# A four-image attention and expert block on eight Trainium2 cores: values projected behind the attention sum, mirrored Gram blocks turned instead of computed

## The chip, the cores and the metric

The kernel runs on the eight NeuronCores of one Trainium2 chip. Each core handles four of the 32 images by itself; the cores exchange nothing. The metric is the device time of the slowest core, in microseconds (us).

## What is computed

Each image has 128 channels and 1024 positions, and every position is a token of 128 numbers.

```python
h = group_norm(x) * gn_w + gn_b                      # 32 groups of 4 channels
q, k, v = split(qkv_w @ h + qkv_b)
attn = softmax(q.T @ k / sqrt(128))                  # 1024 x 1024
t = tokens(x + proj_w @ (v @ attn.T) + proj_b)
xn = ln(t); u = xn / norm(xn)
w = softmax((u @ u.T) ** 2)                          # 1024 x 1024, the Gram matrix squared
t = t + w @ xn
z = ln(t)
shared = (silu(z @ sg) * (z @ su)) @ sd
p = softmax(z @ router); keep the two largest of 8
t = t + shared + sum_e p_e * (silu(z @ G_e) * (z @ U_e)) @ D_e
```

The square and the exponential act on each element of a symmetric matrix, so exp(gram²) is symmetric too.

## The kernel before, in words

A 1024x1024 matrix is worked on in eight row tiles of 128, called t. A product that has to be exact to nearly 32 bits is split into high and low parts and done as three matmuls (`three`, `three_wide`; in the rows the types fp32r); where both operands are plain 32-bit floats, one product is one matmul, which the profile counts as two instructions. PSUM is divided into three slots of 128x1024 (`slots`) and one sum of 128x1024 (`total`, in two halves). The table `USES` hands the slots to the steps in a fixed rotation; whoever fills a slot waits until the step three places ahead in the table has been read (`slot_read`).

Per image the steps are: group norm (`channel_moments`, `group_means`, `group_variance`, `group_rstd`, `group_scale`), its output `h_hi`, `h_lo` and the exact `h_full`; `queries` (query and key weights are folded into one matrix); `project_values`, which multiplies `h_full` by the folded value-and-projection matrix `vp` and which ScalarE copies out (`read_values`); `scores`, `row_max`, `exp0`; the exponentials turned, for image 0 by TensorE (`turn_weights`), for the others by VectorE in 32x32 blocks and DMAs (`transpose_blocks`, `move_blocks`); `attend`, which sums the values with them into `total`; `read_attended`; `turn_attended`, eight transposes that bring the sum from channel-major to token-major; `add_attended`, which divides by the softmax sum and adds the input tokens, to which GpSimd has added the bias (`bias_tokens`). Then a layer norm (`ln1_*`), the unit vectors (`cosine_*`), the second attention, which is `gram`, `exp1` (Square, then Exp in place with the row sum) and `context_tile`; and then the layer norm `ln2_*`, the router (`route`, `pick_experts`), the experts (`expert`, `gate_silu`, `gated`, `weigh`) and `down`. In the names of the profile `e` is `e0` or `e1`, `cos_hi` is `h_hi` for image 3, and `x` is `x1` or `x2`.

Each engine runs its list of calls in the order in which it is written out by hand, and each instruction waits only for semaphores. The four images overlap: TensorE goes from a gram tile of image 1 to a scores tile of image 3, and so on. A call that waits therefore holds up everything behind it on its engine. The lists of all five queues are part of what the change touches.

## Time and profile before

| | |
|---|---|
| median of 3 runs | 356.6 us (356.03 to 357.68) |
| the profiled execution, its own time | 354.35 us |
| its span on the slowest core (core 6) | 352.6 us |
| spans of the eight cores | 350.6 to 352.6 us |
| TensorE busy | 339.2 us of the span |
| VectorE, ScalarE, GpSimd busy | 227.5, 179.8, 58.4 us |

The span runs from the first to the last instruction of a core; 1.75 us of the execution's own time lie around it. Busy time of TensorE counts instructions in flight, which overlap in its pipeline, so a matmul's duration is longer than the time after which the next one starts.

### The profile page before, as it was taken

Reading aid. Unit: us, or ns where it says so; the run is one execution under the profiler, and the core shown is the slowest. Engines: PE = TensorE matmul, PEld = TensorE weight load, DVE = VectorE, ACT = ScalarE, POOL = GpSimd, SP = SyncE. Lnnn points to the kernel's source line nnn. Section 1 sums busy time; section 2 is a strip of 40 time slices with the busy share of each in tenths; the row PEclk is TensorE's granted clock in tenths of the full one; section 3 lists DMA queues with packets and bytes.
Section 4 is the critical chain, followed back from the end, with each engine's and each line's share of the span. In section 5 each row is a group of like instructions: output and inputs, shape, how many; then the busy total and the mean of one; then the engine's idle time right before and its main releaser. Section 6 shows DMA issues by size and latency. Waiting matters only on the chain.

```text
span 352.6 us, 6189 instructions; the slowest of 8 cores (350.6 to 352.6 us)
## 1 busy us (share of the span) xinstructions
PE 339.2 (96%) x2301; PEld 307.7 (87%) x2301; DVE 227.5 (65%) x595; ACT 179.8 (51%) x260; POOL 58.4 (17%) x56
## 2 busy tenths in 40 slices
PE   5799999999999999999999999999999999999996
PEld 4679989798898899988889999989899998988786
DVE  4475498989876696767929375754642635677644
ACT  2266763465876513335795331439965677125230
POOL 3200000330204250014320010022300100141050
PEclk9699999999999999999999999999999999999999
DMA  5510104555445253045054445066100000450292
GB/s 143 136 37 2 57 6 103 130 133 140 132 95 149 51 127 84 7 125 113 3 159 89 97 108 141 13 116 123 59 3 1 2 0 2 120 122 32 19 222 92
DMA packets 27630, 29.02 MB, mean 82 GB/s; under 512 B 7184, under 2 KB 20944, under 8 KB 27600
## 3 DMA queue, kind: packets, MB, share of 16 engines
q1 hardware_dynamic: 22912, 24.10, 28.2%
q10 hardware_dynamic: 4688, 4.53, 6.1%
q8 instruction: 18, 0.29, 0.4%
q14 instruction: 12, 0.10, 0.1%
HBM read 13.80 MB, written 2.23 MB: 45 GB/s over the span
## 4 chain that ended last, share of the span: by engine, by line
PE 79%; SPq 6%; DVE 4%; DMA 3%; issue 3%; ACT 3%; ACTq 1%; POOL 1%; DVEq 0%; POOLq 0%
PE total L899 13%; PE total L944 12%; PE total L1000 8%; PE slot L825 7%; PE slot L826 7%; PE slot L828 7%; SPq L349 6%; PE slot L819 5%; PE slot L821 5%; PE slot L820 5%; DMA proj_b_rows<-in_L_conv_proj_b 2%; PE total L996 2%; PE slot L909 2%; ACT e L558 1%; PE slot L966 1%
## 5 line engine op out<-in xcount | busy, mean ns | idle before, releaser
L899 PE MATMUL total<-e0T,values 128*128 128x128 f32 x512 | 61.2, 276 | 0.5 <-ACT values L538 0.5
L899 PEld LDWEIGHTS total<-e0T,values 128*128 128x128 f32 x512 | 59.9, 192 | 1.9 <-ACT values L538 0.6
L944 PEld LDWEIGHTS total<-x,e 128*128 128x128 f32 x512 | 59.7, 192 | 1.9 <-ACT e L584 0.8
L944 PE MATMUL total<-x,e 128*128 128x128 f32 x512 | 60.5, 275 | 0.6 <-ACT e L584 0.6
L1273 DVE TENSOR_REDUCE negmax<-slot 128x1 f32<-128x1024 f32 x32 | 38.9, 1220 | 17.2 <-PE slot L828 16.4
L558 ACT ACTIVATE e<-slot,negmax 128x1024 f32<-128x1024 f32 x32 | 35.5, 1112 | 24.4 <-DVE negmax L1273 15.6
L582 ACT ACTIVATE e<-slot 128x1024 f32<-128x1024 f32 x32 | 32.6, 1018 | 21.2 <-PE slot L828 20.3
L608 ACT ACTIVATE silu<-slot 128x512 f32<-128x512 f32 x32 | 19.1, 599 | 37.1 <-PE slot L821 34.8
L457 POOL TENSOR_TENSOR e0T<-e0T 128x512 f32<-128x512 f32 x16 | 20.7, 1317 | 101.6 <-DMA e0T<-combine_scratch 101.6
L1281 DVE STREAM_TRANSPOSE blocks<-e 128x1024 f32<-128x1024 f32 x24 | 29.5, 1232 | 8.5 <-DMA e0T<-blocks 7.5
L584 ACT ACTIVATE e<-e 128x1024 f32<-128x1024 f32 x32 | 33.9, 1060 | 0.9
L1352 DVE TENSOR_TENSOR e0T<-silu,slot 128x512 f32<-128x512 f32 x32 | 21.9, 684 | 18.6 <-ACT silu L608 18.4
L1000 PE MATMUL total<-routed_down,e0T 128*128 128x128 f32 x256 | 31.6, 275 | 0.0
L1000 PEld LDWEIGHTS total<-routed_down,e0T 128*128 128x128 f32 x256 | 30.6, 192 | 0.7
L825 PE MATMUL slot<-h_hi,u_hi 128*128 128x512 f32 x64 | 26.5, 415 | 0.7 <-DVE u_lo L1339 0.3
L826 PE MATMUL slot<-h_lo,u_hi 128*128 128x512 f32 x64 | 25.1, 393 | 0.0
L484 POOL TENSOR_TENSOR ln_pow<-ln_base,exponents 128x16 f32<-128x16 f32 x4 | 11.6, 2910 | 50.7 <-DVE ln_base L1516 50.7
L825 PE MATMUL slot<-cos_hi 128*128 128x512 f32 x48 | 20.0, 417 | 0.0
L828 PE MATMUL slot<-h_hi,u_lo 128*128 128x512 f32 x64 | 19.8, 391 | 0.0
L826 PE MATMUL slot<-cos_lo,cos_hi 128*128 128x512 f32 x48 | 18.8, 392 | 0.0
L464 POOL TENSOR_TENSOR imageT<-imageT,vp_bias_rows 128x1024 f32<-128x1024 f32 x4 | 9.6, 2388 | 44.0 <-DMA imageT<-in_x_tokens 39.6
L1314 DVE SCALAR_TENSOR_TENSOR tokens<-total,e_rrows,tokens 128x128 f32<-128x128 f32 x32 | 8.7, 341 | 11.4 <-PE total L944 11.4
(177 smaller groups left out, 595.9 us busy)
## 6 DMA issues: line engine op xcount, KB each, us to landing
e0T<-blocks SPq DMA_DIRECT2D x160, 64.0 KB, 2.0
e0T<-combine_scratch SPq DMA_DIRECT2D x24, 256.0 KB, 7.0
image<-in_x SPq DMA_DIRECT2D x8, 256.0 KB, 3.3
imageT<-in_x_tokens SPq DMA_DIRECT2D x4, 512.0 KB, 3.8
e0T<-blocks ACTq DMA_DIRECT2D x32, 64.0 KB, 2.1
out<-tokens SPq DMA_DIRECT2D x8, 256.0 KB, 2.0
e0T<-combine_scratch ACTq DMA_DIRECT2D x8, 256.0 KB, 5.3
e<-in_L_ffn_W_gate SPq DMA_DIRECT2D x1, 256.0 KB, 4.0
```

The costliest lines, as they stand in the source:

```text
L558: eng.activation(e0[:, t % 2, :], whole(slot), ACT.Exp, bias=negmax[:, t:t + 1], accum_out=den[:, t:t + 1]).then_inc(slot_read[slot], 1)
L582: eng.activation(e1[:, t, :], whole(slot), ACT.Square).then_inc(slot_read[slot], 1)
L584: eng.activation(e1[:, t, :], e1[:, t, :], ACT.Exp, accum_out=e1_rows[:, n % 2, t:t + 1])\
L825: eng.matmul(slots[slot][:, k, :], a_hi, b_hi[:, cols(k)], start=True, stop=False)
L826: eng.matmul(slots[slot][:, k, :], a_hi, b_lo[:, cols(k)], start=False, stop=False)
L828: last = eng.matmul(slots[slot][:, k, :], a_lo, b_hi[:, cols(k)], start=False, stop=True)
L899: last = eng.matmul(total[k][:, tile(j)].rearrange("p (a j) -> p a j", a=QUADS), values[:, m, :], exps[:, m], start=(m == 0), stop=(m == T ...
L944: last = eng.matmul(total[k][:, tile(j)], e1[:, t, tile(i)], x1[n % 2][:, t, :], start=(t == 0 and j == 0), stop=(t == T - 1 and j == TK - ...
L1000: last = eng.matmul(total[k][:, tile(j)], hidden[:, q, tile(k * TK + j)], routed_down[:, q, :], start=False, stop=(q == Q - 1 and j == TK ...
L1273: eng.tensor_reduce(negmax[:, t:t + 1], whole(slot), AX.X, ALU.max, negate=True).then_inc(max_done, 1)
L1281: eng.transpose(blocks[:, pair % 2, :, half, :].rearrange("p c (m j) -> p m c j", j=32), e0[:, t % 2, :].rearrange("p (m c i) -> p m c i", ...
L1352: eng.tensor_tensor(hidden[:, q, cols(k)], silu[:, slot, :], slots[slot][:, 1, :], ALU.mult)\
```

## The change

Three things change, and with them the hand-written orders.

**Values.** `project_values` and `read_values` go. `attend` sums the raw input tokens (`imageT`) instead of projected values. The scale of the group norm and the matrix `vp` are put behind the sum: ScalarE scales `vp` once per image (`scale_values`), and `project_attended` multiplies the attended sum by it where `turn_attended` transposed it, so the result is token-major without a transpose. The shift of the group norm gives the same row for all tokens: one matmul (`project_shift`), one VectorE instruction (`read_shift`), and `bias_tokens` adds it, now into a buffer `skip` of its own. `imageT` gets two buffers.

**Gram.** Row tiles t are paired. Left of the pair's diagonal block (0, 2, 4 or 6 blocks of 128 columns, `MIRRORED`) nothing is multiplied: TensorE transposes the finished exponentials of the earlier tiles into the slot, and waits for them (`e1_done`) ahead of the transposes. `exp1` copies these columns with their row sum, and squares and exponentiates only the rest; the two row sums are added in `invert_rows`.

**Orders.** All lists are rearranged, and the table `USES` with them. The first loads on SyncE's queue are in a new order, and `pad_shared` moves from the head of VectorE's list into image 1.

```diff
+MIRRORED = [0, 0, 2, 2, 4, 4, 6, 6]
...
-        values = sb("values", [P, T, C])
         attended = sb("attended", [P, N])
-        imageT = sb("imageT", [P, T, C])
+        imageT = [sb(f"imageT{i}", [P, T, C]) for i in range(2)]
+        skip = sb("skip", [P, T, C])
+        vp_scaled = sb("vp_scaled", [P, BATCH, C])
+        shift_rows = sb("shift_rows", [P, C])
...
             def load_tokens(n):
-                if n > 0:
-                    slot, before = place(n - 1, "attended")
-                    eng.wait_ge(slot_read[slot], before + 1)
-                eng.dma_start(imageT[:, :, :], x_tokens[n]).then_inc(tokens_loaded, 16)
+                if n > 1:
+                    eng.wait_ge(total_filled[K - 1], SUM_PLACE["attended", n - 2] + 1)
+                    eng.wait_ge(tokens_biased, n - 1)
...
             load_image(0)
             load_group()
+            load_image(1)
             load_tokens(0)
-            load_image(1)
             load_experts()
             load_image(2)
-            move_blocks(1, 0, 1)
...
             def bias_tokens(n):
-                eng.wait_ge(tokens_loaded, 16 * (n + 1))
-                slot, before = place(0, "fold_values")
+                eng.wait_ge(tokens_loaded[n % 2], 16 * (n // 2 + 1))
+                slot, before = place(n, "shift")
                 eng.wait_ge(slot_read[slot], before + 1)
-                eng.tensor_tensor(imageT[:, :, :], imageT[:, :, :],
-                                  vp_bias_rows[:, :].unsqueeze(1).broadcast_to([P, T, C]), ALU.add)\
+                if n > 0:
+                    slot, before = place(n - 1, "attended")
+                    eng.wait_ge(slot_read[slot], before + 1)
+                eng.tensor_tensor(skip[:, :, :], imageT[n % 2][:, :, :],
+                                  shift_rows[:, :].unsqueeze(1).broadcast_to([P, T, C]), ALU.add)\
                    .then_inc(tokens_biased, 1)
...
+                own = slice(MIRRORED[t] * P, N)
+                if MIRRORED[t] > 0:
+                    turned = slice(0, MIRRORED[t] * P)
+                    eng.activation(e1[:, t, turned], whole(slot)[:, turned], ACT.Copy,
+                                   accum_out=e1_rows[:, n % 2, 1, t:t + 1])
+                eng.activation(e1[:, t, own], whole(slot)[:, own], ACT.Square).then_inc(slot_read[slot], 1)
                 eng.wait_ge(slot_read[slot], before + 1)
-                eng.activation(e1[:, t, :], e1[:, t, :], ACT.Exp, accum_out=e1_rows[:, n % 2, t:t + 1])\
+                eng.activation(e1[:, t, own], e1[:, t, own], ACT.Exp, accum_out=e1_rows[:, n % 2, 0, t:t + 1])\
...
-            def read_values(n):
-                slot, before = place(n, "value")
-                eng.wait_ge(slot_filled[slot], before + 1)
-                copy(values[:, :, :].rearrange("p t c -> p (t c)"), whole(slot)).then_inc(slot_read[slot], 1)
+            def scale_values(n):
+                eng.wait_ge(gn_step, GN_STEPS * (n + 1))
+                if n == 0:
+                    slot, before = place(0, "fold_values")
+                    eng.wait_ge(slot_read[slot], before + 1)
+                eng.activation(vp_scaled[:, n, :], vp[:, :], ACT.Copy, scale=gn_scale[:, 0:1]).then_inc(vp_scaled_done, 1)
...
-            def project_values(n):
+            def project_shift(n):
+                eng.wait_ge(gn_step, GN_STEPS * (n + 1))
                 if n == 0:
                     fold, folds = place(0, "fold_values")
                     eng.wait_ge(slot_read[fold], folds + 1)
-                slot = fill(n, "value")
-                for t in range(T):
-                    last = eng.matmul(slots[slot][:, t // TK, tile(t % TK)], h_full[:, tile(t)], vp[:, :],
-                                      start=True, stop=True)
-                last.then_inc(slot_filled[slot], 1)
+                slot = fill(n, "shift")
+                eng.matmul(slots[slot][:, 0, 0:C], gn_shift[:, 0:1].broadcast_to([P, P]), vp[:, :], start=True, stop=True)\
+                   .then_inc(slot_filled[slot], 1)
 
...
-                    value, values_before = place(n, "value")
-                    eng.wait_ge(slot_read[value], values_before + 1)
+                    eng.wait_ge(tokens_loaded[n % 2], 16 * (n // 2 + 1))
...
-                    last = eng.matmul(total[k][:, tile(j)].rearrange("p (a j) -> p a j", a=QUADS), values[:, m, :], exps[:, m],
+                    last = eng.matmul(total[k][:, tile(j)].rearrange("p (a j) -> p a j", a=QUADS), imageT[n % 2][:, m, :],
+                                      exps[:, m],
...
-            def turn_attended(n, k):
+            def project_attended(n, k):
+                if k == 0:
+                    eng.wait_ge(vp_scaled_done, n + 1)
                 eng.wait_ge(total_read[k], SUM_PLACE["attended", n] + 1)
                 slot = fill(n, "attended")
                 for j in range(TK):
                     t = k * TK + j
-                    last = eng.transpose(slots[slot][:, k, tile(j)], attended[:, tile(t)], ident[:, :])
-                last.then_inc(attended_turned if k == 0 else slot_filled[slot], 1)
+                    last = eng.matmul(slots[slot][:, k, tile(j)], attended[:, tile(t)], vp_scaled[:, n, :],
+                                      start=True, stop=True)
+                last.then_inc(attended_projected if k == 0 else slot_filled[slot], 1)
 
...
-                three_wide(slot, hi[:, tile(t)], lo[:, tile(t)], hi, lo).then_inc(slot_filled[slot], 1)
+                own = MIRRORED[t] * P
+                parts = [(k, max(own - k * CHUNK, 0)) for k in range(K) if own < (k + 1) * CHUNK]
+                for k, left in parts:
+                    dst, part = slots[slot][:, k, left:], slice(k * CHUNK + left, (k + 1) * CHUNK)
+                    eng.matmul(dst, hi[:, tile(t)], hi[:, part], start=True, stop=False)
+                    eng.matmul(dst, hi[:, tile(t)], lo[:, part], start=False, stop=False)
+                for k, left in parts:
+                    dst, part = slots[slot][:, k, left:], slice(k * CHUNK + left, (k + 1) * CHUNK)
+                    last = eng.matmul(dst, lo[:, tile(t)], hi[:, part], start=False, stop=True)
+                if MIRRORED[t] > 0:
+                    eng.wait_ge(e1_done, n * T + MIRRORED[t])
+                for i in range(MIRRORED[t]):
+                    last = eng.transpose(slots[slot][:, i // TK, tile(i % TK)], e1[:, i, tile(t)], ident[:, :])
...
+            def clear_mirror_sums():
+                eng.memset(e1_rows[:, :, 1, :], 0.0).then_inc(sums_cleared, 1)
...
+            def read_shift(n):
+                slot, before = place(n, "shift")
+                eng.wait_ge(slot_filled[slot], before + 1)
+                if n > 0:
+                    eng.wait_ge(tokens_biased, n)
+                eng.tensor_tensor(shift_rows[:, :], slots[slot][:, 0, 0:C], vp_bias_rows[:, :], ALU.add)\
...
-                eng.reciprocal(e1_rrows[:, :], e1_rows[:, n % 2, :]).then_inc(rrows_done, 1)
+                eng.tensor_tensor(e1_sums[:, :], e1_rows[:, n % 2, 0, :], e1_rows[:, n % 2, 1, :], ALU.add)\
+                   .then_inc(rows_summed, 1)
+                eng.wait_ge(rows_summed, n + 1)
```

At the head of TensorE's list stood (`total<-ident` is the warm-up, `slot<-e` the two folds, `gn_sums` the group means, `h_hi,qk_hi` the first queries):

```order
L1008 MATMUL total<-ident 128x128 x9
L853 MATMUL slot<-gn_sums,group_mean 128x2
L836 MATMUL slot<-e 128x128
L837 MATMUL slot<-bias_q,e 128x1
L838 MATMUL slot<-ident,e 128x128
L844 MATMUL slot<-e 128x128
L845 MATMUL slot<-e,bias_v 128x128
L1008 MATMUL total<-ident 128x128 x3
L819 MATMUL slot<-h_hi,qk_hi 128x512
L820 MATMUL slot<-h_lo,qk_hi 128x512
L821 MATMUL slot<-h_hi,qk_lo 128x512
```
and now stands:

```order
L1040 MATMUL total<-ident 128x128 x12
L853 MATMUL slot<-e 128x128
L854 MATMUL slot<-bias_q,e 128x1
L855 MATMUL slot<-ident,e 128x128
L870 MATMUL slot<-gn_sums,group_mean 128x2
L861 MATMUL slot<-e 128x128
L862 MATMUL slot<-e,bias_v 128x128
L836 MATMUL slot<-h_hi,qk_hi 128x512
L837 MATMUL slot<-h_lo,qk_hi 128x512
L838 MATMUL slot<-h_hi,qk_lo 128x512
```
The three warm-ups that lay between the folds and the queries are ahead of everything, the group means stand behind the first fold, and behind the queries come the scores at once, where the values stood.

VectorE, the same place (the group norm of image 0), before:

```order
L1459 COPY gn_group<-slot 128x2
L1461 SCALAR_TENSOR_TENSOR gn_negvar<-gn_group 128x1
L1464 TENSOR_SCALAR gn_var<-gn_negvar 128x1
L1472 TENSOR_TENSOR gn_scale<-gn_rstd,gnw 128x1
L1474 TENSOR_TENSOR gn_mscale<-gn_group,gn_scale 128x1
L1476 TENSOR_TENSOR gn_shift<-gnb,gn_mscale 128x1
L1243 SCALAR_TENSOR_TENSOR qk_lo<-slot,qk_hi 128x128
L1482 TENSOR_SCALAR h_full<-image,gn_scale,gn_shift 128x512 x2
L1488 TENSOR_TENSOR h_lo<-h_full,h_hi 128x512 x2
```
and now:

```order
L1503 COPY gn_group<-slot 128x2
L1505 SCALAR_TENSOR_TENSOR gn_negvar<-gn_group 128x1
L1508 TENSOR_SCALAR gn_var<-gn_negvar 128x1
L1286 COPY vp<-slot 128x128
L1287 TENSOR_TENSOR vp_bias_rows<-slot,proj_b_rows 128x128
L1516 TENSOR_TENSOR gn_scale<-gn_rstd,gnw 128x1
L1518 TENSOR_TENSOR gn_mscale<-gn_group,gn_scale 128x1
L1520 TENSOR_TENSOR gn_shift<-gnb,gn_mscale 128x1
L1279 SCALAR_TENSOR_TENSOR qk_lo<-slot,qk_hi 128x128
```
The reading of the folded value matrix (`vp`, `vp_bias_rows`), which waits for the second fold, has moved ahead of the group norm's scale.

TensorE in image 3's gram matrix, before: tile 3, then context tiles 0 and 1 (`total<-x1,e1`), then tile 4:

```order
L825 MATMUL slot2<-h_hi 128x512
L826 MATMUL slot2<-h_lo,h_hi 128x512
L825 MATMUL slot2<-h_hi 128x512
L826 MATMUL slot2<-h_lo,h_hi 128x512
L828 MATMUL slot2<-h_hi,h_lo 128x512 x2
L944 MATMUL total0<-x1_1,e1 128x128 x4
L944 MATMUL total1<-x1_1,e1 128x128 x4
L944 MATMUL total0<-x1_1,e1 128x128 x4
L944 MATMUL total1<-x1_1,e1 128x128 x4
L825 MATMUL slot0<-h_hi 128x512
L826 MATMUL slot0<-h_lo,h_hi 128x512
```
and now tile 3 from its second matmul on, context tile 0, tile 4:

```order
L957 MATMUL slot2<-h_lo,h_hi 128x256
L956 MATMUL slot2<-h_hi 128x512
L957 MATMUL slot2<-h_lo,h_hi 128x512
L960 MATMUL slot2<-h_hi,h_lo 128x256
L960 MATMUL slot2<-h_hi,h_lo 128x512
L964 MATMUL slot2<-ident,e1 128x128 x2
L976 MATMUL total0<-x1_1,e1 128x128 x4
L976 MATMUL total1<-x1_1,e1 128x128 x4
L956 MATMUL slot0<-h_hi 128x512
L957 MATMUL slot0<-h_lo,h_hi 128x512
L960 MATMUL slot0<-h_hi,h_lo 128x512
L964 MATMUL slot0<-ident,e1 128x128 x4
```
Six matmuls of 512 columns have become three of 512, three of 256 and two transposes in tile 3, and three of 512 and four transposes in tile 4; one context tile stands between the two, where there were two.

## Rows read from the trace of the kernel before

**Rows 1.** The page: the span and its first part

```profile
span 352.6 us, 6189 instructions; the slowest of 8 cores (350.6 to 352.6 us)
PE 339.2 (96%) x2301; PEld 307.7 (87%) x2301; DVE 227.5 (65%) x595; ACT 179.8 (51%) x260; POOL 58.4 (17%) x56
```

**Rows 2.** PE's waits over the span: us in total, times, longest

```profile
PE slot L844 <- DMA proj_b_rows<-in_L_conv_proj_b: 3.2, 1, 3.2
PE slot L966 <- DVE x_lo L1333: 1.2, 2, 0.6
PE total L899 <- ACT values L538: 0.5, 1, 0.5
```

**Rows 3.** The chain in order of time: start us, us, engine, tile, line, instructions

```profile
25.80 1.78 PE slot L909 x16
27.57 1.79 PE total L899 x16
154.72 1.78 PE slot L872 x16
```

**Rows 4.** Timeline of PE: start us, us; gram tiles 2, 3 (image 3) begin

```profile
276.44 0.40 PE L825 MATMUL slot<-h_hi 128*128 128x512 f32 x1
277.81 0.39 PE L825 MATMUL slot<-h_hi 128*128 128x512 f32 x1
```

**Rows 5.** Timeline of PE: two of the router's 16-column matmuls

```profile
217.77 0.26 PE L968 MATMUL slot<-router_high,x_lo 128*128 128x16 f32 x1
217.88 0.26 PE L966 MATMUL slot<-router_parts,x_hi 128*128 128x16 f32 x1
```

**Rows 6.** A group of PE instructions: busy us, mean ns, idle

```profile
L909 PE MATMUL slot<-ident,e 128*128 128x128 f32 x64 | 8.1, 274 | 0.0
```

**Rows 7.** Timeline of the start of the program, engines as named

```profile
3.28 3.81 PE L1008 MATMUL total<-ident 128*128 128x128 f32 x18 [3.28 <-POOL group_mean L449]
6.93 0.28 PE L853 MATMUL slot<-gn_sums,group_mean 128*128 128x2 f32 x2
10.29 1.32 DVE L1488 TENSOR_TENSOR h_lo<-h_full,h_hi 128x512 fp32r<-128x512 f32 x2
13.14 0.77 PE L819 MATMUL slot<-h_hi,qk_hi 128*128 128x512 f32 x1
15.84 2.40 PE L872 MATMUL slot<-vp,h_full 128*128 128x128 f32 x16
18.57 0.50 PE L825 MATMUL slot<-h_hi,u_hi 128*128 128x512 f32 x1 [0.33 <-DVE u_lo L1339]
```

**Rows 8.** Stages of cores 6 and 5; granted clock third last

```profile
10.00:13.00 3.00, 1.99 (x9) 2.02 (x10) 2.09 (x5) 0.81 (x2) 0.13 (x1) 0.50 0.09 22
...
216.00:219.40 3.40, 3.40 (x17) 3.30 (x16) 2.67 (x14) 1.54 (x2) 0.00 (x0) 0.50 0.14 31
```

**Rows 9.** Groups of ACT instructions: busy us, mean ns of one

```profile
L582 ACT ACTIVATE e<-slot 128x1024 f32<-128x1024 f32 x32 | 32.6, 1018 | 21.2 <-PE slot L828 20.3 <-issue 0.8
L584 ACT ACTIVATE e<-e 128x1024 f32<-128x1024 f32 x32 | 33.9, 1060 | 0.9
L584 ACT ACTIVATION_READ_ACCUMULATOR e<-e 128x1 f32 x32 | 5.9, 186 | 0.0
L538 ACT ACTIVATE cos_hi<-slot 128x512 fp32r<-128x512 f32 x6 | 3.4, 596 | 9.9 <-PE slot L924 9.9
```

**Rows 10.** Timeline of ACT: a table load, and two exp1 tiles begin

```profile
250.28 1.28 ACT L584 ACT_TABLE_LOAD   x1
...
276.69 1.03 ACT L582 ACTIVATE e<-slot 128x1024 f32<-128x1024 f32 x1 [6.32 <-PE slot L828]
...
278.81 1.00 ACT L582 ACTIVATE e<-slot 128x1024 f32<-128x1024 f32 x1
```

**Rows 11.** Stages of core 6: PE, PEld, DVE, ACT, POOL busy us (instructions), clock

```profile
60.00:80.00 20.00, 19.29 (x133) 17.07 (x132) 17.84 (x48) 9.39 (x14) 6.16 (x4) 1.00 0.58 134
...
240.00:260.00 20.00, 20.00 (x125) 17.76 (x124) 12.94 (x45) 19.23 (x26) 4.59 (x3) 1.00 0.26 62
```

More of the change, by code:

```diff
@@ L684, in _ @@
             read_turned(4)
+            scale_values(1)
             exp0(0, 7)
@@ L708, in _ @@
             move_blocks(1, 3, 1)
+            exp0(2, 0)
+            exp0(2, 1)
             read_attended(1, 0)
-            for i in range(0, 3):
-                exp0(2, i)
+            exp0(2, 2)
             exp1(0, 1)
@@ L1022, in _ @@
             turn_weights(1)
+            project_shift(0)
+            attend(0, 0)
             turn_weights(2)
-            attend(0, 0)
+            turn_weights(3)
+            scores(0, 4)
             group_means(1)
-            turn_weights(3)
-            for i in range(4, 7):
-                scores(0, i)
+            scores(0, 5)
             attend(0, 1)
+            scores(0, 6)
             turn_weights(4)
@@ L1120, in _ @@
             gram(1, 1)
-            down(0, 0, 3)
             scores(3, 3)
             down(0, 1, 0)
-            for i in range(2, 5):
-                gram(1, i)
+            gram(1, 2)
+            gram(1, 3)
+            down(0, 0, 3)
+            for i in range(1, 4):
+                down(0, 1, i)
+            gram(1, 4)
+            gram(1, 5)
+            for i in range(0, 3):
+                context_tile(1, i)
             scores(3, 4)
-            down(0, 1, 1)
-            gram(1, 5)
@@ L1158, in _ @@
-            expert(1, 0, 0)
-            turn_attended(3, 1)
-            for i in range(1, 4):
+            project_attended(3, 0)
+            project_attended(3, 1)
+            for i in range(0, 4):
                 expert(1, 0, i)
@@ L1208, in _ @@
                 expert(2, 0, i)
-            for i in range(0, 3):
-                expert(2, 1, i)
+            expert(2, 1, 0)
+            expert(2, 1, 1)
             down(2, 0, 0)
+            expert(2, 1, 2)
             expert(2, 1, 3)
@@ L1217, in _ @@
             down(2, 0, 3)
+            down(2, 1, 0)
             shared(3)
-            for i in range(0, 4):
+            for i in range(1, 4):
                 down(2, 1, i)
@@ L1223, in _ @@
                 expert(3, 0, i)
-            for i in range(0, 3):
+            for i in range(0, 4):
                 expert(3, 1, i)
-            down(3, 0, 0)
-            expert(3, 1, 3)
-            for i in range(1, 4):
+            for i in range(0, 4):
                 down(3, 0, i)
```

430 lines of the change are left out of this document (218 added, 212 removed).

## The prediction

> **What bounds the kernel now.** I read the page first: TensorE is busy 96% of the span, VectorE 65%, ScalarE 51% [rows 1]. So the time is TensorE's list of work plus what it waits. The waits of TensorE come next: after the start the longest is 0.6 us, and those that I use are three: 3.2 us for the last small load at the start, 1.2 us for the low part of the second layer norm in two places, 0.5 us for the copied values [rows 2]. The chain in order of time then gives the price of whole calls, and the timeline the step from one matmul to the next. For a pipelined engine that step is the cost, and the duration is not. Last, the stages: from 60 to 80 us VectorE works 17.84 of 20 us, from 240 to 260 us ScalarE 19.23 of 20 [rows 11]. There another engine is close behind TensorE, and work taken off TensorE alone need not show.
>
> **Prices on TensorE.** Sixteen instructions of 32-bit floats, that is eight products, take 1.79 us, 0.22 a product [rows 3]. Sixteen transposes take 1.78 us, 0.11 each [rows 3]. A gram tile of six 512-column matmuls takes 277.81 - 276.44 = 1.37 us, 0.23 a matmul [rows 4]. A 256-column matmul of that kind is not in the trace. Matmuls of 16 columns start every 0.11 us [rows 5], so it costs 0.11 at least; it costs 0.23 at most. I take half of 0.23, 0.115, since the price of the wide one is mostly its columns, and keep both ends.
>
> **Terms on TensorE.**
> 1. Values. Four calls of 1.78 us go [rows 3]. The first stands between the queries and the first scores, where TensorE would otherwise wait for the query's low part [rows 7], so it gives nothing. Three give 5.3, and the 0.5 us wait for their copy goes too [rows 2]: -5.8 us.
> 2. Eight transposes per image (0.88) become eight products (1.79): +0.9 each, +3.6 us.
> 3. The shift: one product per image, 4 x 0.22 = +0.9 us.
> 4. Gram. Tiles 0 and 1 stay. Tiles 2 and 3 now cost 3 x 0.23 + 3 x 0.115 + 2 x 0.11 = 1.25 and give 0.12 each. Tiles 4 and 5 cost 0.69 + 0.44 = 1.13 and give 0.24. Tiles 6 and 7 cost 0.345 + 0.66 = 1.01 and give 0.36. Per image 2 x 0.72 = 1.44, in all -5.8 us. If 256 columns cost as much as 512, the 48 such matmuls add 5.5 us and the term is -0.3.
>
> Sum of the work: -7.1 us.
>
> **One price against a rule.** All instructions of the transposes' group have a mean duration of 274 ns [rows 6], and yet 16 of them take 1.78 us [rows 3]: they overlap. The Trainium skill (TensorE: Matmul & The Clock Gate, Part 4: PE-mode transpose) gives about 275 ns for a transpose within a kernel (of bf16 data). That agrees with the duration in the trace. If the duration were the cost, 96 transposes at 0.274 instead of 0.11 would add 15.8 us to term 4, and the change would lose; this is the last rival below.
>
> **The start.** Before, the group means start at 6.93, the low parts of h come 3.4 us later, the queries start at 13.14 behind the second fold and the warm-ups, and the first scores at 18.57, of which the last 2.7 us are the high and low part of the query with the values in their shadow [rows 7]. Now twelve warm-ups and a fold stand ahead of the group means. Eighteen warm-up instructions took 3.6 us, 0.2 each [rows 7]; six more are 1.2, or 0.7 at the full clock, and the fold's five add about 0.5. So the group means come at about 8.1 to 8.7. The 512 KB of tokens now queue behind image 1, which waits for h; they no longer compete with the last small load, so the second fold should not be late, and VectorE's read of it should fit beside the reciprocal root on GpSimd. The queries can start some 4.1 us after the group means (3.4, and half of the 1.32 us of h_lo), at 12.2 to 12.8. That is 0.3 to 0.9 earlier than before. Against it stands the clock. With TensorE idle after the folds the granted clock was 0.50, the lower of its two levels (1.2 GHz), from 10 to 13 us [rows 8]. Now the idle time ahead of the queries is about 3 us, and another 2.7 us behind them has no work at all, where the values ran. At half clock the queries and the first three scores tiles cost up to 1.4 us each on top. I take +1.0 us, between -1 and +3.
>
> **New waits.** A mirrored tile ties TensorE to ScalarE: its transposes need the Exp of the tile before the pair, and everything behind them on TensorE's list stands still. `exp1` of a whole tile takes 2.1 us (278.81 - 276.69) [rows 10]. Of a mirrored one it takes a copy, a Square and an Exp over fewer columns and one more accumulator read. From 1018 ns at 1024 columns and 596 at 512 a column costs 0.82 ns and an instruction 174 ns [rows 9]. Tile 2 then costs 0.38 + 0.19 + 0.80 + 0.85 + 0.1 = 2.3 us, tiles 4 and 5 about 2.1, tiles 6 and 7 1.9. ScalarE as a whole gains 0.3 us per image and no more. Where much other work lies between pairs nothing waits. The tight places are three.
> - Image 3, tile 4. From the start of context tile 7 of image 2, TensorE works 1.79 + 1.26 + 1.26 + 1.79 + 0.69 = 6.8 us to the transposes. ScalarE has tile 1 (2.1, ends at 2.3), waits until tile 2 is filled at 3.05, and then needs 2 x 2.3 us: 7.8. Wait 1.0 to 1.1 us.
> - Image 2, tile 4. Two `down` calls (0.9 each) and 0.69 lie behind tile 3, 2.5 us against 2.4 of exp1. An ScalarE table load of 1.28 us in tile 2 [rows 10], in the stage where ScalarE is full [rows 11], decides it: 0.3 us.
> - Image 0, tile 4, and image 1, tile 4: 4.8 and 4.3 us of cover, 0.2 us together.
>
> Together +1.5 us. On the other side, in images 0 and 1 more work now lies between `turn_normed2` and `route`; in image 1, where one of the two waits of 0.6 us is, it becomes 3.6 us: -0.6 us.
>
> Costed at nothing: four more 128x128 reads and the moved `pad_shared` on VectorE, under ScalarE's 0.6 us for a read of 512 columns each [rows 9]; they lie beside TensorE's work, but in the stage at 60 us, where VectorE is 89% busy, they are bare if it falls behind, about 1 us. The scaling of `vp` on ScalarE and the second token buffer are free for the same reason.
>
> **Sum.** -7.1 + 1.0 + 1.5 - 0.6 = -5.2 us against the profiled execution's own 354.35. The median of the runs is 2.25 us above that; I move it by the same amount: 356.6 - 5.2 = 351.4 us.
>
> **Rivals.** About 0.5% (1.8 us) is what a measurement of this kernel can tell from no change.
> - *All of it shows.* The start comes out a us shorter and the waits on the Exp are covered: -7.1 - 0.6 - 1.0 = -8.7, 347.9 us. For it: the listed waits are all 1 us or less, and before hardly any wait is left after the start [rows 2]. Against: ScalarE's full stage.
> - *Another engine takes most of it.* VectorE's 89% stage becomes the bound (its work grows by about 1 us there), and `exp1` runs late in two or three more pairs at 0.7 us each: -5.2 + 3 = -2.2, about 354.4 us.
> - *The clock.* On core 5 the granted clock was 0.50 from 216 to 219.4 us [rows 8], directly behind the transposes, the wait and the narrow matmuls of image 1's `turn_normed2` and `route`; half of 3.4 us was lost. The mirrored tiles bring more stretches of transposes. One such stretch more on the slowest core is +1.7: 353.1 us; two 354.8.
> - *256 columns cost like 512.* +5.5: 356.9 us, no change. Nothing in the trace speaks for it.
> - *Slower: TensorE in lockstep with exp1.* Eight pairs have less than about 5 us of cover behind them (tile 4 in every image, tile 2 in images 1 to 3, tile 6 in image 2). If ScalarE is one tile (2.2 us) later than I reckon at six of them, 6 x 2.2 less a slack of 0.8 each is 8.4 us, and the time 359.8. It decides once the further waits pass 5.2 + 1.8 = 7.0 us, 0.9 a pair. For it: ScalarE's 19.23 of 20 us; against: before, context tiles wait on the same Exp and lose 0.6 us at most in one place.
> - *Transposes cost their duration of 0.274 us*: 351.4 + 15.8 = 367 us. The row of sixteen in 1.78 us speaks against it.
>
> **How the numbers follow.** Chances: my forecast 0.45 (its own range 349.5 to 353.5), all of it 0.17, another engine 0.17, the clock 0.08, 256 like 512 0.03, lockstep 0.08, transposes 0.02. Faster by over 0.5% means under 354.8: the first two, two thirds of the third and nearly all of the clock, 0.80. Within 0.5%: the rest of the third and the clock, the 256 columns, 0.11. Slower 0.09. The range of 8 in 10 runs from 346.5, a us below "all of it" for a start that is better still, to 356.0.
>
> **What would show it.** Right: the six matmuls of a tile 4 replaced by three and four transposes that together take 1.13 us; the step behind a 256-column matmul 0.11 to 0.12 us; TensorE busy 7 us less; a wait of TensorE's transposes on the Exp near 1 us in image 3 and sums of such waits under 2.5 us; first scores between 17.5 and 20 us. Wrong: 0.2 us steps behind 256 columns; waits on the Exp of more than 5 us in all; waits of `attend` or the queries on VectorE between 60 and 130 us; the first scores behind 21 us; the lower clock level in the gram stages.

## The result, and the profile after

The changed kernel takes 364.45 us (median of 4 runs, 362.42 to 365.97) against 356.44 for the kernel before on the same chip: 1.022 times as long, interval 1.017 to 1.026. The forecast was 351.4, and its range ended at 356.0. In some executions the cores of one die run at a lower granted clock, whatever the kernel; these are left out of the medians and ratios below. The page of the changed kernel (core 4, the slowest; columns as in [rows 1]) and its chain that ended last (shares of the span by engine, then by line; SPq is SyncE issuing DMAs):

```profile
span 362.1 us, 6306 instructions; the slowest of 8 cores (355.9 to 362.1 us)
PE 337.5 (93%) x2325; PEld 306.3 (85%) x2325; DVE 232.1 (64%) x604; ACT 173.6 (48%) x310; POOL 58.0 (16%) x56
...
PE 51%; SPq 19%; DVE 14%; issue 8%; DMA 3%; POOL 2%; ACT 2%; POOLq 0%; DVEq 0%
SPq L356 18%; PE total L914 8%; PE total L976 6%; PE total L1032 6%; PE slot L842 3%; PE slot L843 3%; PE slot L845 3%; DMA e0T<-blocks 3%; PE slot L836 2%; DVE blocks L1325 2%; PE slot L838 2%; PE slot L837 2%; PE slot L956 2%; DVE tokens L1358 2%; PE slot L957 2%
```

The chain of the kernel before, by engine, was:

```profile
PE 79%; SPq 6%; DVE 4%; DMA 3%; issue 3%; ACT 3%; ACTq 1%; POOL 1%; DVEq 0%; POOLq 0%
```

TensorE is busy 1.7 us less than in [rows 1], yet the span is 9.5 us longer, so waits came in. And 18% of the chain lies in SyncE's issue of the turned blocks (`move_blocks`, L356), where it was 6%; the prediction never mentions this queue. The share says where the chain runs and not what was lost: `old_ops_new_orders` below is as slow, with 4% in SyncE's issues. TensorE's waits of the changed kernel (us in total, times, longest), which answer to [rows 2]:

```profile
PE total L914 <- DMA e0T<-blocks: 3.6, 3, 2.5
...
PE slot L836 <- DVE h_lo L1532: 2.8, 1, 2.8
PE slot L842 <- DVE u_lo L1383: 2.5, 1, 2.5
PE total L914 <- issue: 2.2, 1, 2.2
PE slot L987 <- DVE normed L1538: 2.2, 2, 2.0
...
PE slot L836 <- DVE e0T L1396: 1.0, 1, 1.0
...
PE slot L964 <- ACT e L600: 0.6, 1, 0.6
```

`attend` waits for blocks, the start for VectorE twice, `turn_normed2` for the normalised tokens ("issue" is a wait for which the profile names nothing; the one of 2.2 us is ahead of `attend(3,0)`). The wait that was to be feared, transposes behind the Exp (L964), is 0.6 us. Three stages of the same core (length, busy us of PE, PEld, DVE, ACT, POOL, then the granted clock, DMA share, GB/s), as in [rows 8]:

```profile
11.60:21.80 10.20, 6.32 (x14) 4.57 (x15) 3.61 (x7) 2.46 (x4) 0.00 (x0) 0.50 0.70 151
71.00:76.00 5.00, 2.64 (x20) 2.31 (x18) 4.25 (x17) 0.23 (x1) 1.36 (x2) 1.00 0.73 165
76.40:79.80 3.40, 3.40 (x18) 3.40 (x18) 2.60 (x4) 0.61 (x1) 2.65 (x3) 0.50 0.44 97
```

In the start, with its waits, TensorE has the lower of its two levels (0.50, 1.2 GHz) for 10.2 us. [rows 8] cut 3 us out of a stretch that was 6.9 us long on the slowest core before:

```profile
9.90:16.80 6.90, 5.79 (x21) 5.24 (x22) 2.19 (x6) 1.63 (x3) 2.36 (x1) 0.51 0.55 147
```

Over the eight cores that first stretch is 0 to 6.9 us before and 3.5 to 10.3 us now. A second one, of 3.4 us, follows the wait for image 1's blocks. The queue of these blocks, before and after (start us, us, instructions; timeline of SyncE):

```profile
53.88 21.29 SPq L349 DMA_DIRECT2D e0T<-blocks  x32
```

```profile
57.35 23.22 SPq L356 DMA_DIRECT2D e0T<-blocks  x33
```

It starts 3.5 us later, and one issue takes 0.67 us before and 0.70 after. Sixteen issues make up a pair of tiles, some from ScalarE, so what starts late stays late: `attend(1,2)` starts at 76.18 instead of 71.84.

**The account.** For every kernel I took each call on TensorE from its start to the next call's start, and split it. Its *own* time is its instructions at the steps of full clock that the traces show (0.231 us for 512 columns, 0.115 for 256, 0.112 for an instruction of a 128-column product, 0.109 for a transpose, for which [rows 3] give 0.111). The rest is *lost*, to waits or half clock. Medians over the 8 cores, by stage: I up to scores(0,3), II to queries(2) (image 1's blocks), III to attend(3,1), IV to turn_combine(2) (Gram tiles of images 2 and 3), V the end. The account is of the one profiled execution; the times are medians in us, with the kernel before beside it on the same chip. Between chips compare the ratios, since the kernel before itself takes 355.9 to 357.5.

| kernel | time / before | own | I | II | III | IV | V | lost |
|---|---|---|---|---|---|---|---|---|
| before | 356.4 | 331.2 | 7.3 | 1.5 | 0.8 | 1.0 | 1.8 | 13.1 |
| after | 364.5 / 356.4 | 322.5 | 11.4 | 6.5 | 3.3 | 2.2 | 5.8 | 28.8 |
| both_old_order | 362.3 / 356.7 | 322.5 | 9.8 | 2.4 | 7.4 | 8.6 | 1.8 | 29.9 |
| values_only | 358.3 / 356.7 | 328.6 | 9.3 | 2.4 | 1.1 | 2.9 | 1.8 | 17.3 |
| gram_only | 363.3 / 356.7 | 325.1 | 7.5 | 1.7 | 6.9 | 9.9 | 1.8 | 27.0 |
| new_old_start | 360.2 / 356.7 | 322.5 | 10.8 | 3.7 | 3.4 | 2.2 | 6.1 | 26.4 |
| old_ops_new_orders | 365.2 / 357.3 | 331.2 | 8.8 | 3.5 | 2.9 | 1.9 | 5.8 | 23.1 |
| gram_spread | 358.2 / 357.3 | 325.1 | 7.9 | 1.6 | 5.2 | 4.8 | 3.0 | 21.4 |
| both_spread | 358.3 / 357.3 | 322.5 | 10.3 | 1.9 | 4.9 | 4.3 | 1.8 | 23.7 |
| new_mended | 361.7 / 357.5 | 322.5 | 10.9 | 2.6 | 8.2 | 2.7 | 4.5 | 28.7 |
| new_tail | 363.5 / 357.5 | 322.5 | 11.3 | 6.7 | 3.3 | 2.2 | 4.5 | 27.8 |
| new_image1 | 365.1 / 357.5 | 322.5 | 12.4 | 5.9 | 3.8 | 2.2 | 5.6 | 30.4 |
| new_mended_sync | 356.2 / 355.9 | 322.5 | 10.5 | 2.5 | 2.8 | 2.2 | 4.5 | 22.0 |
| gram_spread_2 | 356.5 / 355.9 | 325.1 | 7.5 | 1.6 | 5.1 | 3.6 | 2.7 | 19.3 |
| before_new_start | 357.6 / 355.9 | 331.2 | 9.0 | 3.0 | 0.8 | 2.6 | 1.9 | 16.6 |
| both_spread_warm11 | 358.3 / 355.9 | 324.9 | 6.9 | 2.6 | 5.8 | 4.0 | 1.9 | 21.4 |
| new_mended_shift | 355.3 / 356.0 | 322.5 | 9.9 | 3.0 | 4.6 | 2.2 | 4.6 | 23.9 |
| new_mended_all | 355.3 / 356.0 | 324.9 | 6.1 | 2.8 | 3.0 | 2.2 | 4.3 | 18.0 |
| gram_mended | 365.0 / 357.5 | 325.1 | 8.1 | 1.6 | 11.3 | 3.2 | 3.1 | 28.0 |

So 8.7 us of work were saved and 15.7 lost. Of the 15.7 about 4 are slow matmuls: what the steps in the stretches of the lower level take over the full-clock step adds up to 5.5 us in the median core, against 1.4 before. The rest is waits. (The slowest core loses some 1 to 4 us more than the median one, as half-clock stretches fall unevenly; that is why small gains in the table may not show in the time.)

### The profile page after: what moved, and what is told of

Same layout as the page of the kernel before. It is cut to its first block, busy times and chain, and to the rows that moved or that the text cites. A ratio compares the mean times of both kernels' runs of the same rounds, so it can differ in the third digit from the quotient of the medians.

```text
span 362.1 us, 6306 instructions; the slowest of 8 cores (355.9 to 362.1 us)
## 1 busy us (share of the span) xinstructions
PE 337.5 (93%) x2325; PEld 306.3 (85%) x2325; DVE 232.1 (64%) x604; ACT 173.6 (48%) x310; POOL 58.0 (16%) x56
## 3 DMA queue, kind: packets, MB, share of 16 engines
q1 hardware_dynamic: 22912, 24.10, 27.8%
## 4 chain that ended last, share of the span: by engine, by line
PE 51%; SPq 19%; DVE 14%; issue 8%; DMA 3%; POOL 2%; ACT 2%; POOLq 0%; DVEq 0%
SPq L356 18%; PE total L914 8%; PE total L976 6%; PE total L1032 6%; PE slot L842 3%; PE slot L843 3%; PE slot L845 3%; DMA e0T<-blocks 3%; PE slot L836 2%; DVE blocks L1325 2%; PE slot L838 2%; PE slot L837 2%; PE slot L956 2%; DVE tokens L1358 2%; PE slot L957 2%
## 5 line engine op out<-in xcount | busy, mean ns | idle before, releaser
L914 PE MATMUL total<-e0T,imageT 128*128 128x128 f32 x512 | 62.7, 280 | 5.9 <-DMA e0T<-blocks 3.6
L914 PEld LDWEIGHTS total<-e0T,imageT 128*128 128x128 f32 x512 | 61.0, 196 | 7.7 <-issue 4.0
L1032 PE MATMUL total<-routed_down,e0T 128*128 128x128 f32 x256 | 32.6, 281 | 1.1 <-POOL e0T L463 1.1
L842 PE MATMUL slot<-h_hi,u_hi 128*128 128x512 f32 x64 | 27.6, 432 | 2.8 <-DVE u_lo L1383 2.5
L598 ACT ACTIVATE e<-slot 128x1024 f32<-128x1024 f32 (+3 forms) x32 | 22.4, 699 | 6.9 <-PE slot L960 6.9
L600 ACT ACTIVATE e<-e 128x1024 f32<-128x1024 f32 (+3 forms) x32 | 23.6, 738 | 0.9
L473 POOL TENSOR_TENSOR skip<-imageT,shift_rows 128x1024 f32<-128x1024 f32 x4 | 9.5, 2378 | 66.1 <-DVE tokens L1345 47.6
L1403 DVE TENSOR_TENSOR e0T<-e0T 128x512 f32<-128x512 f32 x16 | 13.3, 851 | 7.2 <-DMA e0T<-combine_scratch 7.1
L596 ACT ACTIVATE e<-slot 128x256 f32<-128x256 f32 (+2 forms) x24 | 14.2, 591 | 7.4 <-PE slot L964 7.3
L500 POOL TENSOR_TENSOR ln_rstd<-ln_base,exponents 128x8 f32<-128x8 f32 x4 | 6.6, 1640 | 68.9 <-DVE ln_base L1591 68.9
```

The costliest lines, as they stand in the source:

```text
L598: eng.activation(e1[:, t, own], whole(slot)[:, own], ACT.Square).then_inc(slot_read[slot], 1)
L600: eng.activation(e1[:, t, own], e1[:, t, own], ACT.Exp, accum_out=e1_rows[:, n % 2, 0, t:t + 1])\
L842: eng.matmul(slots[slot][:, k, :], a_hi, b_hi[:, cols(k)], start=True, stop=False)
L914: last = eng.matmul(total[k][:, tile(j)].rearrange("p (a j) -> p a j", a=QUADS), imageT[n % 2][:, m, :], exps[:, m], start=(m == 0), stop= ...
L1032: last = eng.matmul(total[k][:, tile(j)], hidden[:, q, tile(k * TK + j)], routed_down[:, q, :], start=False, stop=(q == Q - 1 and j == TK ...
```

## The experiments

### Parts and orders taken apart

Of the new operations each part alone, and both, stand in the lists of before; `new_old_start` is the changed kernel with the start of before.

```
 both_old_order: all lists and USES as before, with
-project_values(n)  read_values(n)   turn_attended(n,k)
+project_shift(n)   scale_values(n)  project_attended(n,k)
 values_only:    as both_old_order, with
-MIRRORED = [0, 0, 2, 2, 4, 4, 6, 6]
+MIRRORED = [0, 0, 0, 0, 0, 0, 0, 0]
 gram_only:      the kernel before, with the new gram, exp1, invert_rows
 new_old_start:  after, with the start of before on all engines; of it, TensorE's list:
-            warm_up(2) warm_up(1) fold_queries() group_means(0) fold_values()
+            group_means(0) fold_queries() fold_values() warm_up(2) warm_up(1)
```

> All new operations (raw tokens summed and projected behind, scaled weights, shift row, mirrored Gram blocks), but every engine's list and the slots in the order of the kernel before; the shift product, its read and the loads of tokens stand where the value product, its read and the loads stood. Theory 'orders' (the operations save what was forecast, the new places of work lose it again): 348 to 352 us. Theory 'blocks chain' (VectorE's transposes, the issue queue of the turned blocks and their landing were already as late as TensorE, so that TensorE's saving comes back as waits whatever the order): 354 to 358 us, with waits of attend for the blocks of images 1 and 3 of 3 us or more. Theory 'operations' (one of the new operations costs more than its rows say): 360 us or more.

> The part on the values alone, in the orders of before; the Gram tiles are whole (no block is taken over from the mirrored tile; the row sums are added to a cleared zero row, one small addition more per image). Forecast for this part: values -5.8, project +3.6, shift +0.9, so -1.3, with the start -0.5 to -2: 354.5 to 356 us by 'orders'. 'Blocks chain': 355.5 to 357.5, as the saving of image 1 ahead of attend(1,2) is lost. 'Operations': above 358.

> The part on the Gram tiles alone (mirrored blocks turned by TensorE, row sums in two halves), in the orders and with the values of before. Forecast: -5.8 with waits on Exp of +1 to +1.5: 351 to 352.5 us by 'orders'. 'Blocks chain': image 0's Gram tiles lie behind attend(1,2), so that it keeps their saving; of image 1's tiles, ahead of attend(3,0), 1.5 us are lost: 352.5 to 354.5. 'Operations' (the turned blocks wait for the exponentials of the tile before): 357 or more.

> The changed kernel, with the start of before: group_means(0) ahead of the weight products, 3 warm-up products behind them, the weight row read ahead of query_lo(0), the padding cleared at the head of VectorE's list, load_tokens(0) ahead of load_image(1). Theory 'late start' (the start and the padding make the chain of image 1's blocks late by 2.5 us, and pauses bring the clock down): -3 to -6, so 358.5 to 361.5 us. Theory 'orders' (loss spread over all images): -0.5 to -2, 362.5 to 364.

Measured ratios to before: both_old_order 1.016 (1.010 to 1.022), values_only 1.004 (1.001 to 1.007), gram_only 1.018 (1.013 to 1.023), new_old_start 1.009 (1.006 to 1.012). "Orders" falls as the only cause: in the old orders the Gram part alone costs 6.4 us. "Late start" holds: with the start of before the changed kernel gets 4.6 us of its 7.7 back (1.022 to 1.009), and in the account most of it in stage II (6.5 to 3.7). TensorE's wait in gram_only, and what it looks like at gram(2,6) (timeline: start us, us):

```profile
PE slot L956 <- ACT e L595: 9.0, 6, 2.4
```

```profile
259.66 0.28 PE L949 MATMUL slot<-cos_lo,cos_hi 128*128 128x256 f32 x1
259.77 0.28 PE L952 MATMUL slot<-cos_hi,cos_lo 128*128 128x256 f32 x1
...
261.08 0.59 ACT L593 ACTIVATE e<-slot 128x512 f32<-128x512 f32 x1
...
261.70 0.63 ACT L595 ACTIVATE e<-e 128x512 f32<-128x512 f32 x1
262.23 0.19 ACT L595 ACTIVATION_READ_ACCUMULATOR e<-e 128x1 f32 x1
262.47 1.16 PE L956 MATMUL slot<-ident,e 128*128 128x128 f32 x6 [2.42 <-ACT e L595]
```

The products of the tile are done, the transposes need e1 of the tile before, and TensorE stands 2.42 us with all its list behind it. This is the lockstep rival's mechanism, but under the old orders. In the new ones the same line waits 0.6 us. The step from one 256-column matmul to the next is 0.11 us. values_only shows that the values part saves 2.6 us of work and loses 4.2, of which 2 in stage I. Its time, 358.3, is over the 354.5 to 357.5 that the first two theories allowed, though no operation costs more than its rows say.

### The new orders on the old operations

```
 old_ops_new_orders: the kernel before, all lists as in after, with
-project_shift(n)   scale_values(n)  project_attended(n,k)  read_shift(n)
+project_values(n)  read_values(n)   turn_attended(n,k)
```

> The operations of before (value product, whole Gram tiles) in the orders of the changed kernel on all engines; the value product, its read, the loads of tokens and bias_tokens(3) stand where they stood before. If the new orders themselves lose time (turned blocks of images 1 and 3 late, VectorE's normalise2(3) behind weigh): 359 to 363 us. If they only lose with the new operations: 355 to 358.

It takes 1.024 (1.021 to 1.027) of before: the orders alone, the new start with them, lose 7.8 us with not one operation changed, more than the 359 to 363 us that were expected. Its waits are those of the changed kernel:

```profile
PE slot L846 <- DVE h_lo L1542: 2.8, 1, 2.8
PE slot L982 <- DVE normed L1548: 2.8, 2, 2.2
PE total L926 <- DMA e0T<-blocks: 2.7, 2, 2.5
PE slot L846 <- DVE e0T L1406: 1.4, 1, 1.4
```

### Other work between dependent Gram tiles

```
 gram_spread / both_spread: gram_only / both_old_order, with (TensorE)
-gram(0,6) scores(2,6)                 +scores(2,6) gram(0,6)
-gram(1,3) gram(1,4)                   +gram(1,3) down(0,0,3) down(0,1,1) gram(1,4)
-gram(2,3) down(1,1,3) gram(2,4)       +gram(2,3) down(1,1,2) down(1,1,3) gram(2,4)   (and expert(1,1,3) a place earlier)
-gram(2,5) gram(2,6)                   +gram(2,5) context_tile(2,0) context_tile(2,1) gram(2,6)
-gram(3,1) gram(3,2)                   +gram(3,1) context_tile(2,6) context_tile(2,7) gram(3,2)
```

> The Gram part alone, with the same work put between dependent tiles; values, shift and start as before. 'Wait for Exp': gram_only (363.5) less 9 to 10, so 353 to 355 us. 'Cost by themselves': 359 or more.

> All new operations in the orders of before (as both_old_order, 363.0 us), but with other work put between a Gram tile and the next one that turns its blocks: scores(2,6) between gram(0,5) and gram(0,6); two down tiles between gram(1,3) and gram(1,4); two between gram(2,3) and gram(2,4), two context tiles between gram(2,5) and gram(2,6); two between gram(3,1) and gram(3,2). Theory 'wait for Exp' (TensorE, in its fixed order, stands at the first turned block until the Exp of the tile before has ended: some 11 us at seven places of both_old_order): 352 to 355 us. Theory 'turned blocks cost by themselves' (contention of the added work on ScalarE and TensorE): 359 to 363.

Both come to 1.004 (1.001 to 1.007): by the ratios 5.1 us of the 6.4 and 4.3 of the 5.7 are won back without touching an operation, less than expected, since 1.2 us stayed at gram(1,4) and a new wait of 1.2 us for normed2(2) opened. gram_spread_2 fills those two:

> gram_spread (358.2 us), with a third down tile between gram(1,3) and gram(1,4), and context_tile(3,2) ahead of turn_normed2(2), context_tile(3,3) behind it, so that it no longer waits 1.2 us for normed2(2). 'Wait for what TensorE now comes to early': 1.5 to 2.4 us less, 355.8 to 356.7, a tie with before or 0.3% faster. Rival (each wait that is filled opens another of the same size behind it): 357.5 to 358.5.

1.001 (0.998 to 1.004), a tie; stage IV falls from 4.8 to 3.6.

### Start and clock

before_new_start has the start of the changed kernel alone; in the other two TensorE fills its wait with dummies.

```
 both_spread_warm / both_spread_warm11: both_spread, with
+warm_up(18) / +warm_up(11)          (behind project_shift(0))
```

> The kernel before, with only the start of the changed one: weight products ahead of group_means(0), all warm-up products first, the weight row read ahead of group_scale(0), load_tokens(0) behind load_image(1), padding cleared behind row_max(1,0). Theory 'late start': first scores about 1 us late, and image 1's blocks late too, so attend(1,2) waits 1 us or more: 358.5 to 361 us. Rival 'slack absorbs it': 356.5 to 357.8.

> both_spread with 18 dummy products of 128 columns (ident by ident, into a sum not yet in use) behind project_shift(0), where TensorE otherwise idles 2.5 us for u_lo. Theory 'cover' (the value product of image 0 had stood in that wait, so that its saving is nil, and the idle time brings the first scores to half clock): 1 to 2 us less than both_spread. Theory 'clock elsewhere': same within 0.5 us.

> both_spread (358.3 us; its first scores ran at half clock behind a wait of 2.5 us) with 11 dummy products of 128 columns (2.5 us by the 224 ns apiece seen with 18 of them) in that wait instead of none; 18 were 1.5 us too many. Theory 'idle time brings the clock down': the half clock behind it goes, 356.8 to 357.5 us. Rival (it comes back at a later pause): 358 to 360.

before_new_start is 1.004 (1.002 to 1.006), 1.4 us: between the two theories. Stage I loses 1.7 and stage II 1.5 more, so image 1's blocks have hardly slack. both_spread_warm settles nothing: its four executions took 358.3, 359.3, 363.9 and 364.1 us, and its 18 dummies (4 us at 0.112 an instruction) are longer than the wait of 2.5. With 11, the rows of the first scores (both_spread's, then this one's; PE, core 0):

```profile
15.62 0.79 PE L872 MATMUL slot<-h_hi,u_hi 128*128 128x512 f32 x1 [2.31 <-DVE u_lo L1439]
16.21 0.63 PE L873 MATMUL slot<-h_lo,u_hi 128*128 128x512 f32 x1
16.64 0.63 PE L872 MATMUL slot<-h_hi,u_hi 128*128 128x512 f32 x1
```

```profile
14.68 2.62 PE L1070 MATMUL total<-ident 128*128 128x128 f32 x22
17.15 0.50 PE L872 MATMUL slot<-h_hi,u_hi 128*128 128x512 f32 x1
17.49 0.40 PE L873 MATMUL slot<-h_lo,u_hi 128*128 128x512 f32 x1
17.72 0.39 PE L872 MATMUL slot<-h_hi,u_hi 128*128 128x512 f32 x1
```

Matmuls start 0.43 us apart after the idle wait, 0.23 after the filled one. Over the cores: in both_spread six of eight have the lower level (0.50) during the first scores, in both_spread_warm11 none; on core 6 of both_spread it stayed away with the same idle wait of 2.30 us. Yet the ratio to before is 1.006 (1.004 to 1.009), not less than both_spread's: of the 3.4 us less lost in stage I, 2.4 are the dummies' own work, and II and III lose 1.6 more.

### Mending the changed kernel

new_tail and new_image1 mend one place each; new_mended takes the orders of before up to queries(2), the new ones behind it on TensorE, ScalarE and GpSimd, SyncE's whole list as before, and VectorE's end as before.

```
 new_tail (VectorE), among others
-weigh(2,1,0) weigh(2,1,1) normalise2(3)
+normalise2(3) weigh(2,1,0) weigh(2,1,1)
 new_mended_sync (SyncE), against new_mended, among others
-store_result(0,0) move_blocks(3,0,3) move_blocks(3,0,0) move_blocks(3,0,2) ...
+move_blocks(3,0,1) move_blocks(3,0,2) move_blocks(3,0,3) move_blocks(3,1,0) store_result(0,0) ...
```

> The changed kernel, with VectorE's list from invert_rows(3) on as before (normalise2(3) ahead of weigh(2,1,0); ln2_variance(3) behind the gated tiles). Theory 'VectorE's order at the end' (turn_normed2(3) waits 2.2 us and expert(2,1,0) 1.0 us longer by it): 360.5 to 362 us. Rival (they wait for the loads of the combine rows all the same): 363.5 to 365.

> The changed kernel with its new start, but the lists of VectorE (padding at its head), ScalarE and SyncE for image 1 in the order of before. Theory 'order of the moves' (the turned blocks come late by the order of transposes and moves): the wait at attend(1,2) of 2.9 us and the half clock behind it of 1.4 us go, 360 to 361.5 us. Theory 'late start' (the moves start 2.5 us late with the start and their queue does not catch up): 363 to 365 us, the wait stays above 2 us.

> All new operations. Orders of before up to queries(2) on every engine (start, VectorE's transposes and the moves of image 1's blocks), the new orders behind it, where they keep work between dependent Gram tiles; SyncE's list as before, and VectorE's list of image 3 (from invert_rows(3) on) as before, with normalise2(3) ahead of weigh(2,1,0). Theory 'two places of order' (the new orders lose by the late blocks of image 1 and by VectorE's order at image 3's end, some 5 and 3 us over the cores, and the mirrored tiles need the new order): 353 to 357 us. Theory 'spread loss' (it isn't those places): above 360.

> The same mix of orders with the Gram part alone; the value product stays, as it stands in TensorE's wait for u_lo. TensorE's own work is 2.6 us more than in new_mended, the waits up to the first scores about 3 us less. 'Two places of order': 351.5 to 355.5 us, faster than both kernels. 'Spread loss': above 358.

> new_mended, with SyncE's list from image 2's moves on as in the changed kernel (new_mended had the list of before there, and attend(3,0) waited 5.5 us and ran at half clock for 1.8 more). Theory 'the lists must match' (SyncE takes its waits in order; with VectorE's new order of image 3's transposes the old order of moves stands still at a pair that isn't ready): the wait falls back to about 2 us, 355.5 to 358 us. Rival (the blocks of image 3 are late by VectorE's work itself): 360 or more.

new_tail: 1.017 (1.011 to 1.022), by the ratios 1.9 us less than the changed kernel, within overlapping intervals, and 1.3 in stage V, with the wait for normed2(3) at 1.0 instead of 2.0 us; less than expected. new_image1: 1.023 (1.017 to 1.029), no gain. The wait at `attend(1,2)` is gone, but TensorE now waits ahead of it for ScalarE (window 55 to 75 us; then ScalarE, 56 to 74 us). ScalarE's list is also in order, and four moves of blocks, 2.80 us, stand directly ahead of an exp0 before which ScalarE idles 3.73 us; TensorE waits for that exp0 until 70.69:

```profile
PE slot L867 <- ACT e L568: 1.6, 1, 1.6
PE slot L960 <- ACT attended L548: 1.0, 1, 1.0
```

```profile
66.53 2.80 ACTq L685 DMA_DIRECT2D e0T<-blocks  x4
69.43 1.11 ACT L568 ACTIVATE e<-slot,negmax 128x1024 f32<-128x1024 f32 x1 [3.73 <-issue]
```

So this order of the moves does not mend the late start. new_mended: 1.012 (1.005 to 1.019), with its loss moved to `attend(3,0)`: 5.4 us of wait, then half clock. TensorE's wait there in new_mended, and in new_mended_sync (window 190 to 225 us):

```profile
PE total L943 <- issue: 5.4, 1, 5.4
```

```profile
PE total L943 <- issue: 2.0, 1, 2.0
```

SyncE's queue in new_mended, and in new_mended_sync, which differs in SyncE's list alone (from image 2's moves on):

```profile
181.67 0.35 SPq L340 DMA_DIRECT2D out<-tokens  x1
182.20 31.44 SPq L354 DMA_DIRECT2D e0T<-blocks  x44
```

```profile
175.69 10.43 SPq L354 DMA_DIRECT2D e0T<-blocks  x16
186.17 0.57 SPq L340 DMA_DIRECT2D out<-tokens  x1
186.90 12.10 SPq L354 DMA_DIRECT2D e0T<-blocks  x16
```

In the first the store of image 0's result stands at the head, as it does in the kernel before. The new order of TensorE and VectorE writes that result later, and the moves that are ready wait behind it until 182.20. With the moves ahead of the store they begin at 175.69. That one list is worth 5.4 us in stage III, and 4.1 us of the time by the ratios: new_mended_sync takes 1.001 (0.998 to 1.003) of before, 7.5 us less than the changed kernel with the same operations. gram_mended, with that store at the head too, took 1.023 (1.017 to 1.029), the same wait in it.

### The best version

```
 new_mended_shift: new_mended_sync, with
-project_attended(0,1) project_shift(1)
+queries(1) project_shift(1)
 new_mended_all:   and
+warm_up(11)          (behind project_shift(0))
```

> new_mended_sync (356.3 us), with project_shift(1) and its read moved from behind project_attended(0,1), where TensorE stood 1.4 us for VectorE, to behind queries(1). Theory 'waits that can be filled': 1.0 to 1.4 us less, 354.9 to 355.4, some 0.3% under before. Rival (image 1's blocks are as late, and the wait turns up at attend(1,2), 0.4 us now): 356 to 356.6, the same.

> new_mended_shift with 11 dummy products behind project_shift(0), so that the first scores do not run at half clock (1.2 us at scores(0,0) over the cores of new_mended_sync). 'Waits that can be filled': 1 us less again, 354 to 354.5. Rival (TensorE is ahead of the chain of image 1's blocks): the same as new_mended_shift within 0.5 us.

Ratios 0.9976 (0.9955 to 0.9998) and 0.9978 (0.9956 to 1.0000): 355.3 us for both against 356.0, just faster than before, so that of 8.7 us of saved work 0.8 reach the time. The shift product's new place gives about the 1.1 us that was expected, the intervals of the two ratios overlap. The rival holds for the dummies: no further gain in the time. In the profiled executions the median core loses 5.9 us less, but 2.4 of it are the dummies' own work, and that execution of new_mended_shift took 357.0, 1.7 us over its median. The wait at attend(3,0) stays in new_mended_all:

```profile
PE total L943 <- issue: 1.9, 1, 1.9
PE slot L1016 <- DVE normed L1594: 1.2, 2, 1.1
```

## Why the prediction was wrong

- **Work on TensorE** was right. It said -7.1 with nothing for image 0's values and 0.5 for their copy, so -8.4 of own time; the account says -8.7. A 256-column matmul costs 0.11 to 0.12, a transpose 0.11 a step; the rivals on either price are out.
- **Waits on the Exp, +1.5**, were right in kind and place, and small for these orders: 0.6 on the slowest core for L964, 0.9 in the median core at gram(3,4). For that place the prediction's own terms give 3.05 + 2 x 2.3 = 7.65 against 6.8, a wait of 0.9; it wrote 7.8 and 1.0 to 1.1. gram_only shows that the rival's mechanism was real: it costs 9 us where the tiles stand next to each other.
- **Route, -0.6**: right. The 0.7 us ahead of `route(1)` is gone.
- **The start, +1.0**, was mis-sized, and this is the first term that failed. In stage I the lost time grows by 4.1, and 1.8 of it is the value product that had stood in the wait: +2.3 net, inside the range, which ended at +3. [rows 7] were of core 6, which was the latest of all: its queries began at 13.14, those of the median core at 12.2, and now the median core's begin at 12.9, so that they came 0.7 us later and not 0.3 to 0.9 earlier. But the larger part is what the prediction did not charge at all, the same delay at the blocks of image 1: with the old start stage II loses 2.8 us less and the time is 4.6 us less (new_old_start).
- **The other step that failed** is the one left out: "costed at nothing" named four reads and the padding on VectorE, and nothing of the lists of SyncE, ScalarE and VectorE that the change reorders. SyncE's queue of moves at 0.7 us each is as long as TensorE's stage beside it, and its row was not among those read. The stages' medians grow by 16.8 us, of which II (+5.0), III (+2.5) and V (+4.0) are 11.5. Of II, 0.9 comes with the values part in the old orders (both_old_order), 1.3 with the new orders (new_old_start against it), and 2.8 with the start. III and V are the lists: old_ops_new_orders has +2.1 and +4.0 there without any new operation. In V TensorE waits 2.0 us for normalise2(3) and 1.0 us at expert(2,1,0) for a slot that VectorE has to read (L836 above). Six of eight cores also have the lower clock level there for 3.4 us, from 320 to 326 us on, where one of eight had it before. About 1.3 us of V is normalise2(3) behind two `weigh`, by new_tail. No run mends the rest: new_mended has the old lists of VectorE and SyncE there and still loses 4.5, so it lies with TensorE's, ScalarE's or GpSimd's, and which of them is open.
- "Another engine takes most of it" was the nearest rival, at 354.4. It named the 60 to 80 us stage, where the wait did come, but priced it at a us and not at a queue of 32 issues and the half clock behind.

The change as a whole: its operations needed other orders than the old ones (9 us of waits for the Exp), but the start and the rest of the reordering lost more than the operations saved. new_mended_sync, with the old start and the new order of the Gram tiles, is level with before. Neither half shows in the other's test.

## What to carry to other kernels

When a change rewrites the order of several engines, price each list by itself: for every instruction moved, what it waits for, and what stands behind it on that engine. Queues that only issue DMAs count as an engine, with issues times the time of one. An independent instruction ahead of a dependency wait is cover: before removing its work, ask what the engine does in that time, and at what clock it wakes.

## What the runs showed of the hardware

- One issue of a 64 KB move takes SyncE 0.65 to 0.76 us (21.29 us for 32, 31.44 for 44, 10.43 and 12.10 for 16). The DMA engines were 58% [rows 11] and 73% busy in windows of those stages, which speaks for the issue as the limit; no run separates it from bandwidth. The Trainium skill (DMA: Bandwidth & Descriptors, Rules for kernel authors) says that spreading DMAs over issuing engines brings no bandwidth and only saves the sequencer's issue time. No run here tests the bandwidth; the issue time is on the path of `attend`'s blocks, as new_mended_sync shows by the order of SyncE's list alone. Whether a third issuing engine helps was not tried.
- Behind a wait of 2.3 us with nothing in it the first scores ran at half clock on six of eight cores (both_spread), and on none when dummy products filled it (both_spread_warm11). The kernels of the best version repeat it: five of eight cores in new_mended_shift, none in new_mended_all. In the time of the whole it gave nothing.
